# x halves, expert weights and the first three matrices: one contiguous DRAM block for each load

### What does this kernel compute?

```python
xn = layernorm(x)
h = ln(xn, ln1_w, ln1_b); hx = shift(h)            # the token before
k, v, sr = mix(h, hx, tmk) @ att_kw.T, mix(h, hx, tmv) @ att_vw.T, sigmoid(mix(h, hx, tmr) @ att_rw.T)
a = xn + (sr * wkv(time_decay, time_first, k, v)) @ att_ow.T
h = ln(a, ln2_w, ln2_b); hx = shift(h)
a = a + sigmoid(mix(h, hx, f_tmr) @ f_rw.T) * (square(relu(mix(h, hx, f_tmk) @ f_kw.T)) @ f_vw.T)
top_v, top_i = top_k(softmax(xn @ Wr.T), 2); top_v = top_v / sum(top_v)
for e in range(8):                                  # W1[e]: 512 x 128, W2[e]: 128 x 512
    m += (gelu(xn @ W1[e].T + b1[e]) @ W2[e].T + b2[e]) * weight_of(e)
out = x + a + m
```

### What does the change do?

The host lays the inputs out otherwise, so that what one DMA reads lies in one block of DRAM. Before, the own and the prefix tokens of a partition lay side by side in one tensor, each expert's first and second weights were 2 KB pieces of a 32 KB row, and the first three matrices were 1.5 KB pieces of a 6.5 KB row that also held the later ones. The tiles, the order of the loads and everything after them are the same.

```diff
--- before.py
+++ after.py
@@ -23,7 +23,6 @@
 SMALL = WR + EXP
 
 
-KVR = 3 * P
 O_W, FR_W, FV_W, FK_W = 0, P, 2 * P, 2 * P + HID
 LATER = 2 * P + 2 * HID
 
@@ -33,7 +32,7 @@
 EXT = 1 + TOK
 
 
-def build(nc, x, small, mats, b2, w12, out):
+def build(nc, x_own, x_pre, small, kvr, mats, b2, w12, out):
     f32, f32r = mybir.dt.float32, mybir.dt.float32r
     ALU, ACT, AX = mybir.AluOpType, mybir.ActivationFunctionType, mybir.AxisListType
 
@@ -164,20 +163,20 @@
 
         @block.sync
         def _(sp):
-            sp.dma_start(x_tok[:], x[:, 0]).then_inc(x_own_in, 16)
-            sp.dma_start(xp_tok[:], x[:, 1]).then_inc(x_pre_in, 16)
-            sp.dma_start(w_sb[:, 0, 0, :], w12[:, 0, 0, :]).then_inc(w1_in[0], 16)
-            sp.dma_start(w_sb[:, 1, 0, :], w12[:, 1, 0, :]).then_inc(w1_in[1], 16)
-            sp.dma_start(w_sb[:, 0, 1, :], w12[:, 0, 1, :]).then_inc(w2_in[0], 16)
-            sp.dma_start(w_sb[:, 2, 0, :], w12[:, 2, 0, :]).then_inc(w1_in[2], 16)
-            sp.dma_start(w_sb[:, 1, 1, :], w12[:, 1, 1, :]).then_inc(w2_in[1], 16)
+            sp.dma_start(x_tok[:], x_own).then_inc(x_own_in, 16)
+            sp.dma_start(xp_tok[:], x_pre).then_inc(x_pre_in, 16)
+            sp.dma_start(w_sb[:, 0, 0, :], w12[0, 0]).then_inc(w1_in[0], 16)
+            sp.dma_start(w_sb[:, 1, 0, :], w12[1, 0]).then_inc(w1_in[1], 16)
+            sp.dma_start(w_sb[:, 0, 1, :], w12[0, 1]).then_inc(w2_in[0], 16)
+            sp.dma_start(w_sb[:, 2, 0, :], w12[2, 0]).then_inc(w1_in[2], 16)
+            sp.dma_start(w_sb[:, 1, 1, :], w12[1, 1]).then_inc(w2_in[1], 16)
             sp.dma_start(b2_sb[:], b2).then_inc(b2_in, 16)
-            sp.dma_start(w_sb[:, 2, 1, :], w12[:, 2, 1, :]).then_inc(w2_in[2], 16)
+            sp.dma_start(w_sb[:, 2, 1, :], w12[2, 1]).then_inc(w2_in[2], 16)
             for e in range(3, EXP):
-                sp.dma_start(w_sb[:, e, 0, :], w12[:, e, 0, :]).then_inc(w1_in[e], 16)
-                sp.dma_start(w_sb[:, e, 1, :], w12[:, e, 1, :]).then_inc(w2_in[e], 16)
+                sp.dma_start(w_sb[:, e, 0, :], w12[e, 0]).then_inc(w1_in[e], 16)
+                sp.dma_start(w_sb[:, e, 1, :], w12[e, 1]).then_inc(w2_in[e], 16)
                 if e == 4:
-                    sp.dma_start(mats_sb[:], mats[:, KVR:]).then_inc(mats_in, 16)
+                    sp.dma_start(mats_sb[:], mats).then_inc(mats_in, 16)
             for n in range(NT):
                 sp.wait_ge(out_ready, n + 1)
                 sp.dma_start(out[:, n, :], out_sb[:, n, :]).then_inc(out_stored, 16)
@@ -335,7 +334,7 @@
         @block.scalar
         def _(act):
             act.dma_start(small_sb[:], small).then_inc(small_in, 16)
-            act.dma_start(kvr_sb[:], mats[:, 0:KVR].rearrange("p (n c) -> p n c", c=P)).then_inc(kvr_in, 16)
+            act.dma_start(kvr_sb[:], kvr).then_inc(kvr_in, 16)
             A_ = nc.scalar.activation
 
             def round_w1(e):
@@ -674,19 +673,20 @@
 
     carries = [np.repeat(np.array([[half, 0.0 if half else NEG_BIG]], np.float32), P, axis=0) for half in range(HALVES)]
     smalls = [lay(np.concatenate(columns + [c] + rows, axis=1)) for c in carries]
+    kvr = lay(np.stack([a(w).T for w in (L0_attn_att_kw, L0_attn_att_vw, L0_attn_att_rw)], axis=1))
     mats = lay(np.concatenate(
-        [a(w).T for w in (L0_attn_att_kw, L0_attn_att_vw, L0_attn_att_rw, L0_attn_att_ow, L0_attn_f_rw)]
+        [a(w).T for w in (L0_attn_att_ow, L0_attn_f_rw)]
         + [a(L0_attn_f_vw).T.reshape(HC, P, CH).transpose(1, 0, 2).reshape(P, HID), a(L0_attn_f_kw).T], axis=1))
-    w1 = a(L0_ffn_W1).transpose(2, 0, 1)
-    w2 = a(L0_ffn_W2).transpose(0, 2, 1).reshape(EXP, HC, P, CH).transpose(2, 0, 1, 3).reshape(P, EXP, HID)
-    w12 = lay(np.stack([w1, w2], axis=2))
+    w1 = a(L0_ffn_W1).transpose(0, 2, 1)
+    w2 = a(L0_ffn_W2).transpose(0, 2, 1).reshape(EXP, HC, P, CH).transpose(0, 2, 1, 3).reshape(EXP, P, HID)
+    w12 = lay(np.stack([w1, w2], axis=1))
     b2 = lay(a(L0_ffn_b2))
 
     maps = []
     for core in range(CORES):
         b, half = divmod(core, HALVES)
-        own_and_prefix = np.stack([x[b, half], x[b, 0]], axis=1)
-        maps.append(dict(x=lay(own_and_prefix), small=smalls[half], mats=mats, b2=b2, w12=w12))
+        maps.append(dict(x_own=lay(x[b, half]), x_pre=lay(x[b, 0]), small=smalls[half], kvr=kvr, mats=mats, b2=b2,
+                         w12=w12))
     nc = bacc.Bacc("TRN2", target_bir_lowering=False, num_devices=CORES)
     args = [nc.dram_tensor(n, v.shape, mybir.dt.float32, kind="ExternalInput").ap() for n, v in maps[0].items()]
     out = nc.dram_tensor("out", (P, NT, CH), mybir.dt.float32, kind="ExternalOutput").ap()
```

### Where does the old version spend its time?

How to read it: one execution, slowest core, us unless ns; L and a number is a source line. 1 busy time by engine, 2 the same in 40 slices (tenths; PEclk the granted TensorE clock), 3 DMA queues, 4 the chain that set the end, 5 groups by cost and what they waited for, 6 DMA issues and landing times.

```text
span 89.1 us, 1313 instructions; the slowest of 8 cores (86.1 to 89.1 us)
## 1 busy us (share of the span) xinstructions
PE 77.1 (86%) x478; PEld 63.3 (71%) x478; DVE 56.9 (64%) x156; ACT 44.0 (49%) x72; POOL 6.7 (8%) x22
## 2 busy tenths in 40 slices
PE   3990069999999999999959999999999999939990
PEld 1330068548879579988948998898998869339980
DVE  2007894969999879469999917885199041190651
ACT  2306875962999999019207602905924960220000
POOL 6000930000000130000000000500000000000000
PEclk9999966999999999999999999999999999999999
DMA  0889999999100000000000000000000000000022
GB/s 0 171 181 288 270 336 290 295 284 330 72 7 0 0 0 0 0 0 0 7 0 0 0 0 0 4 0 0 7 0 0 0 0 0 0 0 0 7 59 59
DMA packets 3622, 5.95 MB, mean 67 GB/s; under 512 B 536, under 2 KB 1184, under 8 KB 3616
## 3 DMA queue, kind: packets, MB, share of 16 engines
q1 hardware_dynamic: 3328, 5.64, 21.9%
q10 hardware_dynamic: 288, 0.22, 1.0%
HBM read 5.60 MB, written 0.26 MB: 66 GB/s over the span
## 4 chain that ended last, share of the span: by engine, by line
PE 69%; DVE 11%; DMA 7%; ACT 4%; issue 4%; POOL 2%
PE ps_y L220 26%; DMA x_tok<-x 7%; PE ps_h L191 7%; PE ps_h L193 6%; PE ps_h L192 6%; PE ps_a L316 4%; PE ps_a L308 4%; PE ps_a L197 4%; DVE acc L464 2%; PE ps_a L220 2%; POOL r L649 2%; ACT g L351 1%; PE ps_a L246 1%; DVE xn_tok L490 1%; PE ps_a L275 1%
## 5 line engine op out<-in xcount | busy, mean ns | idle before, releaser
L351 ACT ACTIVATE g<-ps_h,small_sb 128x512 f32<-128x512 f32 x32 | 21.3, 692 | 21.0 <-PE ps_h L193 21.0
L220 PEld LDWEIGHTS ps_y<-w_sb,g 128*128 128x128 f32 x240 | 27.8, 192 | 1.2 <-issue 1.0
L220 PE MATMUL ps_y<-w_sb,g 128*128 128x128 f32 x240 | 28.1, 275 | 0.0
L191 PE MATMUL ps_h<-x_hi,w_hi 128*128 128x512 f32 x32 | 14.0, 438 | 1.0 <-DVE w_lo L444 1.0
L192 PE MATMUL ps_h<-x_lo,w_hi 128*128 128x512 f32 x32 | 12.6, 394 | 0.0
L193 PE MATMUL ps_h<-x_hi,w_lo 128*128 128x512 f32 x32 | 12.6, 394 | 0.0
L191 PEld LDWEIGHTS ps_h<-x_hi,w_hi 128*128 128x128 f32 x32 | 6.1, 192 | 2.8 <-DVE w_lo L444 1.2
L464 DVE SCALAR_TENSOR_TENSOR acc<-ps_y,w_tok,acc 128x128 f32<-128x128 f32 x28 | 7.8, 339 | 0.4 <-PE ps_y L220 0.4
L444 DVE TENSOR_TENSOR w_lo<-w_sb,w_hi 128x512 fp32r<-128x512 f32 x8 | 5.5, 684 | 3.5 <-ACT w_hi L343 3.4
L620 DVE TENSOR_TENSOR kk<-kk 128x512 f32<-128x512 f32 x4 | 2.8, 693 | 7.3 <-ACT kk L416 7.3
L193 PEld LDWEIGHTS ps_h<-x_hi,w_lo 128*128 128x128 f32 x32 | 6.1, 190 | 1.4
(11 more groups left out here) (151 smaller groups left out, 99.6 us busy)
## 6 DMA issues: line engine op xcount, KB each, us to landing
w_sb<-w SPq DMA_DIRECT2D x16, 256.0 KB, 9.3
mats_sb<-mats SPq DMA_DIRECT2D x1, 640.0 KB, 10.5
x_tok<-x SPq DMA_DIRECT2D x1, 256.0 KB, 6.5
xp_tok<-x SPq DMA_DIRECT2D x1, 256.0 KB, 7.2
out<-out_sb SPq DMA_DIRECT2D x4, 64.0 KB, 1.6
kvr_sb<-mats ACTq DMA_DIRECT2D x1, 192.0 KB, 7.4
small_sb<-small ACTq DMA_DIRECT2D x1, 26.5 KB, 6.7
b_sb<-b SPq DMA_DIRECT2D x1, 4.0 KB
```

The costliest lines, as they stand in the source:

```text
L191: mm(dst, w_h, a_h, start=True, stop=False)
L220: last = mm(dst, g[:, e % G_BUFS, m, n * P:(n + 1) * P], w_sb[:, e, 1, m * P:(m + 1) * P], start=(m == 0), stop=(m == HC - 1))
L351: A_(g[:, e % G_BUFS, m, :], H[i % 3][:], ACT.Gelu, bias=vec(B1 + i)).then_inc(gelu_done, 1)
```

### How fast was the old version?

| what | value |
|---|---|
| time, median of 3 runs | 91.85 us (91.5 to 92.11) |
| the profiled execution's own time | 91.29 us |
| its span on the slowest core (core 1) | 89.1 us |
| span and mean granted TensorE clock, core 3 | 86.1 us, 1.000 |
| span and mean granted TensorE clock, core 1 | 89.1 us, 0.981 |
| the other six cores | 86.7 to 88.8 us, 0.980 or 0.981 |
| busy on core 1: PE, DVE, ACT | 77.1, 56.9, 44.0 us |
| chain that ended last, shares | PE 69%, DVE 11%, DMA 7%, issue 4%, ACT 4%, POOL 2% |
| DMA packets on core 1 | 3622, 5.95 MB; under 512 B 536, under 2 KB 1184, under 8 KB 3616 |
| issue to landing: x_tok, xp_tok, kvr_sb, small_sb | 6.5, 7.2, 7.4, 6.7 us |
| issue to landing: w_sb (median of 16), mats_sb | 9.3, 10.5 us |

### Faster or slower?

Change in run time: -1.6%.

The changed kernel takes 90.43 us (median of 4 runs, 90.24 to 90.47), beside 91.69 us for the kernel before (91.50 to 92.11): a ratio of 0.9844, 95% interval 0.9801 to 0.9888, so 1.1 to 2.0% faster (the medians alone give 0.9863). In the profiled executions the slowest core's span went from 89.1 to 88.1 us, and the execution's own time from 91.29 to 90.24 us.

A forecast was written before the change was run, and what follows sets the result against it. The prediction took the slowest core's start to be bound by its own tokens' landing, then TensorE and the chain around it. It forecast 91.85 - 0.6 = 91.2 us, range 89.3 to 92.6 us.

The forecast's parts named there:

- only an earlier landing of the tokens could be worth time: At the slowest core's start: x_tok's load is the chain's first 6.51 us; weights and matrices are needed later.
- eight cores starting at once made the early loads slow: At the early loads: slowness put down mostly to eight cores starting at once, not stride alone; the change leaves that.
- a fifth of the 3.0 us: At the token landing: estimated share of the 89.1 against 86.1 us span difference that contiguous tokens give back, about 0.6 us.
- an earlier landing would shorten the idle gap, and with it the stretch at the lower clock: On core 1, whose clock falls to 0.63 after its idle gap: an earlier landing would shorten this; no separate size.
- The way to the other side: At the early loads: contiguous weights start sooner, share engines, tokens land 1 us later, 92.9 us; slower by over 1%: 0.18.

### Why was the prediction right in its direction, and too small?

The main cause of the gain is the layout of the tokens. With the own and the prefix tokens alone in contiguous blocks, the kernel took 90.17 us against 90.91 for the kernel before on that chip (ratio 0.9923, interval 0.9897 to 0.9950), and the own tokens landed 2.8 to 3.3 us after issue on all eight cores, where before four cores had waited 5.3 to 6.5 us. With the expert weights alone the ratio was 1.0043, with the matrices alone 0.9999, and the late landings stayed. How much of the whole gain the tokens make up is not settled: the whole change took 1.26 us off on one chip and 0.84 on another, the tokens alone 0.74 on a third.

**That only an earlier landing of the tokens could be worth time** was right as to the source, but only the own tokens were reckoned with, and the prefix tokens were left out. On the slowest core after, the own moments start at 3.8 us instead of 7.3. But DVE takes the prefix's moments before it scales the own tokens, and the prefix lands at 1.18 + 6.27 = 7.45 us. The scaling starts at 9.10 us, where it had started at 10.60 (core 1 before, from its chain of waits, then core 5 after, from its timeline):

```profile
10.60 1.12 DVE xn_tok L490 x4
...
9.10 1.10 DVE L489 TENSOR_SCALAR xn_tok<-x_tok,mv,r 128x128 f32<-128x128 f32 x4
```

So 3.4 us of earlier landing (3.1 us after issue instead of 6.5) were 1.5 us at the scaling. TensorE too turns the prefix tokens before the first expert's products, so these depend on both halves; they start at 12.74 us instead of 14.36. The first expert's weights became a wait of 2.1 us on ACT, but the chain of waits doesn't pass through it. At the end of the span 1.0 us was left (89.1 to 88.1).

**That eight cores starting at once made the early loads slow, and that the change leaves this**, was the step that failed. In the kernel before, the cores whose loads began late were the slow ones, but that hung on the addresses. With contiguous tokens a core that had moved nothing by 2.0 us still had them 3.1 us after issue; with only the matrices contiguous, such a core waited 5.5 us. And with token rows at a pitch of 8 KB all eight cores had moved bytes by 2.0 us and still waited 4.2 to 7.1 us. The step argued from the weights, which at a pitch of 32 KB reached 336 GB/s later in the run, to the tokens at 4 KB. Runs with padded token rows show that a pitch can't be judged by another: 32 KB gave 2.9 to 3.6 us.

**The size**, a fifth of the 3.0 us between the fastest and the slowest core, came from that step, and no row stood behind the fifth. It gave 0.6 us; measured were 91.69 - 90.43 = 1.26 us, about twice that. A gain of over 1%, which came, had been given a smaller chance (0.37) than one within 1% (0.45). That the gain stayed far below 3.0 us does not bear out the fifth: the landing was repaired whole, and two thirds went again on the slowest core, to the later prefix and, as argued below, to the clock.

**That an earlier landing would shorten the idle gap, and with it the stretch at the lower clock**, held for the gap alone. Before the first turn TensorE idled 3.75 us on the slowest core instead of 5.32, and the granted clock fell all the same: 0.65 and 0.59 in the windows from 11.1 to 15.6 us, against 0.63 and 0.61 before, means between the levels of 1.2 and 2.4 GHz (0.5 and 1.0). In shorter windows it stands at 0.50 from about 12 to 15 us on both cores, so the products that now start sooner run into it: one takes 0.63 us there, 0.39 behind it. Of the 1.6 us by which the first expert's products start sooner, 1.0 is left when its second product starts (24.14 us instead of 25.18). That the clock took the difference is argued from these rows; no run held it. Two cores of the kernel before agree: the first products started at 11.78 us where the clock stayed at 1.00, and at 11.82 where it fell, and the spans were 86.1 and 86.7 us. Seven cores had lost some clock before, six after.

**The way to the other side**, contiguous weights that start sooner and hold up the tokens, did not come: in the whole change the own tokens land within 3.6 us on every core. With the expert weights alone contiguous the kernel was slower by 0.05 to 0.8% (ratio 1.0005 to 1.0081), far less than that way's 1 us.

What in the address makes it slow is only narrowed down. The runs with padded rows show pitches of 4 and 8 KB late, and 32 KB as early as contiguous rows. In the Trainium skill's DMA: Bandwidth & Descriptors, section Latency and other measured facts, copies get slower with row pitches at large powers of two (103 GB/s at 4 MiB, 214 with 4 KiB more), and channel aliasing is named as an inference. The runs agree in that a pitch can be slow, and no run here goes to such pitches or shows channels. In the kernel before, exactly one core of each pair 0/1, 2/3, 4/5 and 6/7 was late. The Trainium skill's page HBM Reference, section Specifications (TRN2), gives a memory's bandwidth per pair of NeuronCores, about 716 GB/s. The trace agrees with the pairs, but not with a shortage of that bandwidth: from 3.0 to 3.5 us cores 0 and 1 together moved 206 + 112 = 318 GB/s.

### What carries over to other kernels?

When the first load of a kernel sets its start, lay that load out contiguously and read its landing on every core: here one core of a pair waited nearly twice as long as the other (5.3 and 2.9 us), and the slowest sets the time. Don't infer from one strided load that another pitch is harmless. Before counting a gain at the head of the chain, look up the landing of the next loads and the order in which the engines take them; here the prefix, second in DVE's order, left 1.5 of the 3.4 us.

### What did the runs show of the hardware that was not expected?

The same rows of 2 KB landed within 2.9 to 3.6 us at a pitch of 32 KB and within 4.2 to 7.1 us at 8 KB, on one chip. And on many cores whose own tokens come in fast, the loads nearly stop right behind them: 57 and 8 GB/s from 4.0 to 5.0 us on core 2 with the token halves alone, after 362 GB/s. It isn't tied to contiguous rows: at a pitch of 2.5 KB core 2 fell to 89 and 10 GB/s in the same microsecond. In the whole change the prefix landed hardly sooner than before (5.4 us on the mean of the cores, 5.6 before); what causes the gap was not tried.
